# The score matmuls of the first attention, issued as four column tiles of 32 rows

## The edit

Each score matmul with 128 queries as its stationary operand becomes four with 32 queries each. Matmul c of the four writes partitions 32c to 32c + 31 of the tile, as the attend's matmul of head c does in its own buffer. The moving operand, the 512 keys, is the same in all four.

```diff
                     if e.kind == "score":
                         for j in range(2):
-                            last = nc.tensor.matmul(tile[:, j * HALF:(j + 1) * HALF],
-                                                    q_st[e.group][:, e.head, e.tile * P:(e.tile + 1) * P],
-                                                    k_st[e.group][:, e.head, j * HALF:(j + 1) * HALF],
-                                                    start=True, stop=True)
+                            for c in range(HG):
+                                rows = slice(c * DH, (c + 1) * DH)
+                                last = nc.tensor.matmul(tile[rows, j * HALF:(j + 1) * HALF],
+                                                        q_st[e.group][:, e.head, e.tile * P + c * DH:
+                                                                      e.tile * P + (c + 1) * DH],
+                                                        k_st[e.group][:, e.head, j * HALF:(j + 1) * HALF],
+                                                        start=True, stop=True)
                         last.then_inc(score_done.sem, 1)
```

## The computation

```python
q, k, v = (to_heads(q), to_heads(k), to_heads(v))        # H = 8 heads, D = 32, N = 1024 tokens
gate = sigmoid(to_heads(x @ W_gate.T + b_gate))
scores = einsum('bhid,bhjd->bhij', q, k) * D ** (-0.5)
attn = softmax(scores, axis=-1)
out = einsum('bhij,bhid->bhjd', attn, v) * gate          # the sum runs over the query i
return x + out.transpose(0, 2, 1, 3).reshape(B, N, H * D) @ W_final.T + b_final
```

## Baseline

| what | value |
|---|---|
| measured time, median of 3 | 3149.1 us |
| span of the profiled execution | 3156.9 us |
| TensorE (PE) busy in the span | 2859.9 us, 91% |
| VectorE (DVE) / ScalarE (ACT) busy in the span | 2143.6 us, 68% / 2010.8 us, 64% |
| first attention, about | 290 to 1757 us of the span |
| busy in 920 to 1040 us: PE, DVE, ACT | 117.91, 106.17, 105.28 of 120 us |
| granted TensorE clock in 920 to 1040 us | 1.00 |
| score matmuls (L653) | 2048 records, mean 387 ns |
| attend matmuls (L667) | 8192 records, mean 391 ns |
| row maxima (L716, DVE) | 1024, mean 1212 ns |
| exponentials (L766, ACT) | 1024, mean 1113 ns, and 193 ns each to read the sum |

### Its profile

How to read it: one execution, slowest core, us unless ns; L and a number is a source line. 1 busy time by engine, 2 the same in 40 slices (tenths; PEclk the granted TensorE clock), 3 DMA queues, 4 the chain that set the end, 5 groups by cost and what they waited for, 6 DMA issues and landing times. The chain is left out here.

```text
span 3156.9 us, 49153 instructions
## 1 busy us (share of the span) xinstructions
PE 2859.9 (91%) x18838; PEld 1101.4 (35%) x18838; DVE 2143.6 (68%) x3042; ACT 2010.8 (64%) x2973; POOL 1099.3 (35%) x1030
## 2 busy tenths in 40 slices
PE   6885999999999999999999499999997999999475
PEld 3442233333333333333333233333333455455221
DVE  3444888888888888888888744444443545555576
ACT  2324888888888888888888466666663343433153
POOL 5642233223223322322331334444432222222266
PEclk9996999999999999999999699999998999999688
DMA  7640111111011111111111000000000000000011
GB/s 186 182 142 22 40 41 34 27 38 40 25 35 40 35 27 37 40 26 34 40 36 25 0 1 0 0 0 0 0 0 1 1 0 0 0 0 0 4 54 50
DMA packets 59959, 99.67 MB, mean 32 GB/s; under 512 B 22849, under 2 KB 24002, under 8 KB 59906
## 3 DMA queue, kind: packets, MB, share of 16 engines
q1 hardware_dynamic: 48130, 56.99, 7.2%
q0 software_dynamic: 11776, 41.97, 4.6%
HBM read 44.37 MB, written 4.19 MB: 15 GB/s over the span
## 5 line engine op out<-in xcount | busy, mean ns | idle before, releaser
L716 DVE TENSOR_REDUCE nmax<-ring 128x1 f32<-128x1024 f32 x1024 | 1189.8, 1212 | 124.1 <-PE ring L653 122.9
L766 ACT ACTIVATE exps<-ring,nmax 128x1024 f32<-128x1024 f32 x1024 | 1140.2, 1113 | 203.4 <-DVE nmax L716 202.0
L667 PE MATMUL outT<-exps,vz 128*32 128x256 f32 x8192 | 641.7, 391 | 1.6 <-POOL vz L797 1.1
L653 PE MATMUL ring<-k_stack,q_stack 96*128 96x512 f16 x2048 | 619.4, 387 | 21.4 <-DMA k_stack<-split_lo 13.8
L797 POOL TENSOR_TENSOR vz<-v,rz 128x128 f32<-128x128 f32 x257 | 102.5, 399 | 1040.3 <-DVE rz L723 955.4
L1036 ACT ACTIVATE hid<-hps,b 128x1024 f32<-128x1024 f32 x256 | 283.5, 1114 | 210.4 <-PE hps L963 210.4
L667 PEld LDWEIGHTS outT<-exps,vz 128*32 128x32 f32 x8192 | 169.0, 108 | 420.0 <-issue 338.9
L1429 DVE TENSOR_SCALAR a<-sps 128x1024 f32<-128x1024 f32 x128 | 156.2, 1220 | 211.7 <-PE sps L1330 210.1
L1463 ACT ACTIVATE a<-a 128x1024 f32<-128x1024 f32 x128 | 135.3, 1057 | 252.7 <-DVE a L1429 252.7
L653 PEld LDWEIGHTS ring<-k_stack,q_stack 96*128 96x128 f16 x2048 | 120.7, 98 | 458.6 <-ACT exps L766 313.8
L984 PE MATMUL yps<-hid,w 128*64 128x512 f32 x1024 | 270.4, 607 | 2.5 <-ACT hid L1036 1.0
(11 more groups left out here) (238 smaller groups left out, 3696.3 us busy)
## 6 DMA issues: line engine op xcount, KB each, us to landing
q_stack<-split_hi SPq DMA_DIRECT2D x256, 64.0 KB, 2.0
k_stack<-split_hi SPq DMA_DIRECT2D x256, 64.0 KB, 2.0
q_stack<-split_lo SPq DMA_DIRECT2D x128, 64.0 KB, 2.0
k_stack<-split_lo SPq DMA_DIRECT2D x128, 64.0 KB, 2.0
out_h<-h SPq DMA_DIRECT2D x16, 256.0 KB
win<-in_table,idx POOLq DMA_INDIRECT x128, 3.9
w1f<-in_m_w SPq DMA_DIRECT2D x2, 512.0 KB
w<-in_m_w SPq DMA_DIRECT2D x1, 512.0 KB
```

The lines of the kernel that those rows point to most:

```text
L653: last = nc.tensor.matmul(tile[:, j * HALF:(j + 1) * HALF], q_st[e.group][:, e.head, e.tile * P:(e.tile + 1) * P], k_st[e.group][:, e.head ...
L667: last = nc.tensor.matmul(outT[h * DH:(h + 1) * DH, quarter], vz[:, e.n % EG, h * DH:(h + 1) * DH], e_sb[:, e.n % EG, h, quarter], start=f ...
L716: nc.vector.tensor_reduce(nmax[:, e.head:e.head + 1], ring[e.slot][:, :], axis=AX.X, op=ALU.max, negate=True).then_inc(max_done.sem, 1)
L766: nc.scalar.activation(e_sb[:, k, e.head, :], tile[:, :], ACT.Exp, bias=nmax[:, e.head:e.head + 1], scale=1.0, accum_out=zsum[:, k, e.head ...
```

## Measured

Slower: a run takes 2.3% more time than it did.

The changed kernel takes 3222.8 us (median, 3217.1 to 3229.8), beside 3151.7 us for the kernel before in the same comparison: a ratio of 1.0227 (95% interval 1.0202 to 1.0251), slower by about 71 us. The profiled execution has a span of 3228.0 us.

The account below looks back on a forecast made before the run. In the first attention TensorE is fullest (98%), but VectorE paces it between side items. Eleven places a batch at 0.2 to 0.4 us give 35 to 70 us, taken as 45 us: 3104 us, range 3060 to 3152 us.

Parts of the forecast that it names:

- the switch between the two shapes of matmul: First attention, TensorE: changes of matmul shape cost some 0.24 us per score; most should go, 245 us of TensorE work.
- little of that reaches the end: First attention: between side items VectorE paces the stage, 1.18 us per reduction against TensorE's 1.11 us per pair.
- the term for the side work: Eleven projections and transposes per batch, where VectorE starves: 0.2 to 0.4 us each, 35 to 70 us in sixteen batches.
- four column tiles can't be fed with float16 columns at the same time: Score matmuls: the four follow each other, 1.7 us a score, adding 1.3 ms; about 4450 us; any slower outcome 0.15.
- their issue or weight loads add 0.1 to 0.3 us per score tile: Score matmuls: issue or 32-column weight loads don't hide, adding 0.1 to 0.3 us per score; any slower outcome 0.15.

## Review

### Why the prediction was wrong

The forecast was a gain of 45 us (3104 us, range 3060 to 3152 us); the kernel became 71 us slower.

- **Main cause, absent from the forecast: code size in a loop.** The change turns 2 score matmuls into 8 in each of the 64 tiles of a batch, and each brings a weight load, so one turn of TensorE's batch loop grows from 1472 to 2240 matmul and weight-load records. This is the step that failed: the forecast summed what each matmul costs and put nothing for the number of instructions in a turn of the loop. At each of the 13 jumps back TensorE then stands still for 3.6 to 4.3 us and again for 0.8 to 1.5 us, marked "issue" in the profile (64.6 us in total against 4.0 us before), VectorE and ScalarE run dry behind it, and the clock granted to TensorE falls for some microseconds (at one of them a mean of 0.74 in the 20 us with the pause, against 1.00). With the same column tiles and TensorE's loop written out the kernel took 3133.0 us, ratio 0.9933 to the kernel before in place of 1.0227: 0.0294 x 3155 us / 13 = 7.1 us for each jump. That it is the jump over a long body and not the small matmuls is shown by the kernel before with two batches in a turn of the loop: it has no column-tiled score, pauses 3.4 to 3.9 us at each of six jumps, and took 3186.6 us, 34 us more than the 3152.6 us of the kernel before with the loop written out.
- **What the Trainium skill says to that.** Its page Runtime: NRT & Kernel Launch, section Instruction fetch mechanics, states that instructions are prefetched in order in blocks of 16 KiB and that a taken branch to code outside the window forces a fetch before execution goes on. The traces agree: instruction packets of about 16 KB, 185 against 33, and pauses only at the jumps and within 3.4 us behind them. By its figure of 2048 instructions for TensorE, a body of 1856 or 1664 records (column tiles in half or a quarter of the score tiles) would still seem to fit; both paused, at 3199.4 and 3205.9 us, so the edge measured here, between 1472 and 1664 records plus the body's other instructions, is the one to go by.
- **Right: the switch between the two shapes of matmul can be saved.** The forecast said that a change from a 128-column to a 32-column matmul and back costs TensorE some 0.24 us per score tile and goes when both are 32 wide. Two score tiles in a row fell from 0.97 to 0.87 us and two attend quarters from 1.01 to 0.87 us; one score and one quarter took 0.54 + 0.57 us before and take 0.44 + 0.43 us where nothing holds them.
- **Right: little of that reaches the end.** With the loop written out in both kernels the column tiles save 3152.6 - 3133.0 = 19.6 us of the roughly 245 us (an estimate, 1024 score tiles at 0.24 us) that they take off TensorE. VectorE and ScalarE work on almost every tile at their own pace, and with three ring buffers TensorE can't run further ahead; it waits for ScalarE instead.
- **Over-sized: the term for the side work.** The forecast gave each of eleven side items per batch 0.2 to 0.4 us, 35 to 70 us in all. The 19.6 us are 19.6 / (16 x 11) = 0.11 us per item. VectorE's wait behind one query projection fell by 0.24 us (1.79 to 1.55 us), the mean one for an output projection from 0.95 to 0.72 us, but the one for a projection to values stayed at 1.05 us, since TensorE starts it when the ring buffer comes free, with either shape.
- **The rivals that were named did not happen.** The forecast's ways to a slower kernel were that four column tiles can't be fed with float16 columns at the same time, for 4450 us, and, milder, that their issue or weight loads add 0.1 to 0.3 us per score tile. Eight matmuls of 512 columns took 0.43 to 0.44 us where nothing held them, so they stream side by side and their loads are hidden. The Trainium skill, page TensorE: Matmul & The Clock Gate, part 3 (Packing small matmuls), measured a speedup of 2.38 times for three column tiles of 32 columns; here two rounds of four took the 0.43 us of two matmuls with all 128 columns, which agrees in kind. That the kernel would be slower was given a chance of 0.15, for reasons that had no part in it.

### What to carry to other kernels

Before splitting an instruction inside a hardware loop, count what one turn of the loop holds on that engine, weight loads and the doubled float32 matmuls included; on TensorE here a turn of 1472 matmul and weight-load records jumped back in 0.3 us, and one of 1664 or more paid an estimated 4 to 7 us at every jump, at the lower clock behind it too. The signs in a profile are a wait marked "issue" that comes back once a turn, more packets in the instruction queue, and a lower granted clock behind it; writing the loop out on that engine alone took the pauses away. And work taken off an engine whose partners are 88% busy, with a ring of three buffers between them, may return only a small share, here 19.6 of about 245 us.

### What the runs showed of the hardware

- A jump back over a long loop body stopped TensorE for 3.3 to 4.3 us, and in the full change for 0.8 to 1.5 us more soon after; straight code of over 100 instruction packets showed no such pause. Why only the full change has a second pause isn't known: neither the two bodies with column tiles in half or a quarter of the score tiles nor the longer body of 2944 records without column tiles has one.
- The cost begins with a step: none at 1472 records, 53 us at 1664, 44 us at 1856. It is not the same for every body beyond: a jump cost 5.7 us with 2944 records of full-width scores and 7.1 us with 2240 records of column tiles, each against the same kernel with its loop written out.
- Each of the 45 pauses of 3.3 to 4.3 us was followed by some microseconds at the lower clock (eight score matmuls at 1.04 us in place of 0.61 us), which adds to the price of the pause: 5.7 us for a mean pause of 3.7 us in the kernel with two batches in a turn. In the 4 us behind a pause the mean granted clock was 0.50 to 0.67 in all four kernels. In the 4 us after that it was 0.50 to 0.70 in the full change and 0.71 to 1.00 in the other three, so the full change paid for a longer stretch at the lower clock as well as for its second pause.
- Column tiles of a 96-row float16 and a 128-row float32 matmul follow each other without a gap: 0.44 and 0.43 us, where the change of shape had added 0.10 and 0.14 us.
